# Odd quarters of the scores in a second bank while no expert block runs, and another order in the first down group

### What does this kernel compute?

```
x = x + attention(layernorm(x), ctx, ctx)     # softmax(q k / sqrt(32)) v
x = x + moe(layernorm(x))
# moe: top 2 of 8 logits, softmax over the 2; per expert
#      y = silu(x w1_gate) * (x w1_up);  out = y w2;  weighted sum over the 2
```

### What was edited?

While `fused` is false, odd quarters of the scores go to the first bank of `Y`, which no expert block uses then, and ScalarE reads them there. A score then waits for the exponentials of the quarter two before it, the last that read the same bank. In fused steps nothing of this changes.

In the first down group of a block, the 17 products come in another order: the two of the half tile, then high x high and high x low of the five whole tiles, then low x high of the five. The first of each tile waits for its weights and for the high part (`high`; the half tile for `low` as before), the low product of each tile for `low`. Later groups keep their order.

```diff
-                at_least(pe, n["exps"], b * 32 + (4 * kv + q))
-                pe.matmul(SC[:, :], KS[:, sp_, kv, tt * P:(tt + 1) * P],
+                at_least(pe, n["exps"], b * 32 + (4 * kv + q - (not fused)))
+                pe.matmul(SC[:, :] if fused or q % 2 == 0 else Y[:, 0, :], KS[:, sp_, kv, tt * P:(tt + 1) * P],
...
-                if g == 0 and (r == 0 or r % 3 == 2):
+                py, pw = ((0, 0), (0, 1))[r] if r < 2 else ((0, 0), (0, 1), (1, 0))[(r - 2) % 3]
+                if g == 0 and r >= 2:
+                    o = (r - 2) // 2 + 1 if r < 2 * IT else r - 2 * IT + 1
+                    py, pw = (0, r % 2) if r < 2 * IT else (1, 0)
+                if g == 0 and py + pw == 0:
                     pe.wait_ge(w2_in[FULL if o == 0 else o - 1], m * 16 + 16)
+                    pe.wait_ge(high if o else low, m * IT + (o + 1))
+                if g == 0 and py == 1:
                     pe.wait_ge(low, m * IT + (o + 1))
-                py, pw = ((0, 0), (0, 1))[r] if r < 2 else ((0, 0), (0, 1), (1, 0))[(r - 2) % 3]
...
-                act.activation(PF[:, q, :], SC[:, :], ACT.Exp, scale=escale[:, sp_:sp_ + 1])
-                act.activation(PH[:, kv % 2, h, tt, :], SC[:, :], ACT.Exp,
+                src = SC[:, :] if fused or q % 2 == 0 else Y[:, 0, :]
+                act.activation(PF[:, q, :], src, ACT.Exp, scale=escale[:, sp_:sp_ + 1])
+                act.activation(PH[:, kv % 2, h, tt, :], src, ACT.Exp,
```

More of the change, by code:

```diff
@@ L693, in values, with score @@
                 last.then_inc(n["pv"], 1)
-            def score(i, k, par, q):
+            def score(i, k, par, q, fused):
                 b, kv = scu(i, k)
@@ L911, in iteration @@
                 for k in range(8):
-                    score(i, k, par, 0)
+                    score(i, k, par, 0, fused)
                     turn_q(i, k, par, fused)
@@ L916, in iteration @@
                     experts(i, 8 * k + 1, par, fused)
-                    score(i, k, par, 1)
+                    score(i, k, par, 1, fused)
                     experts(i, 8 * k + 2, par, fused)
@@ L920, in iteration @@
                     experts(i, 8 * k + 3, par, fused)
-                    score(i, k, par, 2)
+                    score(i, k, par, 2, fused)
                     turn_k(i, k, fused)
@@ L931, in iteration @@
                     experts(i, 8 * k + 5, par, fused)
-                    score(i, k, par, 3)
+                    score(i, k, par, 3, fused)
                     turn_x(i, k, fused)
@@ L944, in _, with exps @@
             act.wait_ge(filled, 3)
-            def exps(i, k, par, q):
+            def exps(i, k, par, q, fused):
                 b, kv = scu(i, k)
@@ L1065, in iteration @@
                 for k in range(8):
-                    exps(i, k, par, 0)
+                    exps(i, k, par, 0, fused)
                     experts(i, 8 * k, par, fused)
@@ L1076, in iteration @@
                     experts(i, 8 * k + 1, par, fused)
-                    exps(i, k, par, 1)
+                    exps(i, k, par, 1, fused)
                     experts(i, 8 * k + 2, par, fused)
@@ L1089, in iteration @@
                     experts(i, 8 * k + 3, par, fused)
-                    exps(i, k, par, 2)
+                    exps(i, k, par, 2, fused)
                     experts(i, 8 * k + 4, par, fused)
@@ L1093, in iteration @@
                     experts(i, 8 * k + 5, par, fused)
-                    exps(i, k, par, 3)
+                    exps(i, k, par, 3, fused)
                     experts(i, 8 * k + 6, par, fused)
```

### What does the profiler show before the change?

One profiled execution on the slowest core, in us unless ns is written; L12 is line 12 of the kernel. 1 busy time (PEld: TensorE's weight loads), 2 busy tenths in 40 slices (PEclk: granted clock), 3 DMA queues, 4 the chain that ended last, 5 costly groups with the idle time before them and its releaser, 6 DMA issues. The chain is left out here.

```text
span 9385.3 us, 218436 instructions
## 1 busy us (share of the span) xinstructions
PE 8541.4 (91%) x75588; PEld 5030.2 (54%) x75588; DVE 6143.3 (65%) x12065; ACT 4576.0 (49%) x7066; POOL 3732.8 (40%) x4974
## 2 busy tenths in 40 slices
PE   4466669999999999999999999999999999899999
PEld 3333345555555555555555555555555555477777
DVE  7888887677777766776777767777766775222222
ACT  3466665555555555555555555555555554111111
POOL 0055554444444444444444444444444444111111
PEclk7656669999999999999999999999999999999999
DMA  9942135444445454444554444445554454466665
GB/s 366 344 176 103 51 99 149 137 141 139 140 145 147 143 146 137 144 138 137 147 147 142 143 135 144 141 138 147 147 143 142 137 144 138 130 247 242 242 246 188
DMA packets 477436, 1504.27 MB, mean 160 GB/s; under 512 B 94856, under 2 KB 115336, under 8 KB 476304
## 3 DMA queue, kind: packets, MB, share of 16 engines
q1 hardware_dynamic: 383280, 1203.45, 38.1%
q0 software_dynamic: 93152, 287.65, 12.7%
HBM read 1103.63 MB, written 407.16 MB: 161 GB/s over the span
## 5 line engine op out<-in xcount | busy, mean ns | idle before, releaser
L872 PE MATMUL e_y<-e_xt,e_w 128*128 128x512 f16 x14520 | 3518.7, 380 | 0.9 <-DMA e_w<-w_parts 0.9
L958 ACT ACTIVATE a_p<-a_sc,a_escale 128x512 f32<-128x512 f32 x2048 | 1408.2, 688 | 2289.1 <-PE a_sc L705 2213.9
L1185 POOL TENSOR_TENSOR a_pl<-a_p,a_ph 128x512 f16<-128x512 f32 x1024 | 1284.1, 1254 | 2755.3 <-ACT a_ph L959 2755.2
L1351 DVE TENSOR_REDUCE a_nmax<-a_mx 128x2 f32<-128x512 f32 x2048 | 1405.7, 687 | 1112.0 <-PE a_mx L722 1100.3
L872 PEld LDWEIGHTS e_y<-e_xt,e_w 128*128 128x128 f16 x14520 | 1372.6, 97 | 1369.7 <-issue 13.2
L893 PE MATMUL e_y<-e_w,e_yt 128*128 128x512 f16 x7480 | 1863.1, 379 | 41.4 <-DVE e_yt L1514 41.4
L959 ACT ACTIVATE a_ph<-a_sc,a_escale 128x512 f16<-128x512 f32 x2048 | 1397.2, 682 | 0.0
L705 PE MATMUL a_sc<-a_qs,a_ks 128*128 128x512 f16 x2048 | 839.9, 410 | 286.3 <-ACT a_ph L959 257.8
L893 PEld LDWEIGHTS e_y<-e_w,e_yt 128*128 128x128 f16 x7480 | 695.0, 97 | 698.0 <-issue 65.3
L722 PE MATMUL a_mx<-a_ks,a_qs 96*128 96x256 f16 x4096 | 854.9, 293 | 110.5 <-DVE a_nmax L1351 109.0
L1365 DVE COPY a_qs<-a_tr 64x1024 f16<-64x1024 f16 (+1 forms) x1024 | 702.8, 686 | 180.6 <-issue 83.7
(11 more groups left out here) (207 smaller groups left out, 11132.8 us busy)
## 6 DMA issues: line engine op xcount, KB each, us to landing
e_w<-w_parts SPq DMA_DIRECT2D x935, 512.0 KB, 3.4
h_w<-w_parts SPq DMA_DIRECT2D x425, 512.0 KB, 6.5
w_parts<-w_parts SPq DMA_DIRECT2D x136, 512.0 KB, 4.8
a_x<-in_x SPq DMA_DIRECT2D x64, 1024.0 KB, 5.0
a_xres<-in_x SPq DMA_DIRECT2D x64, 1024.0 KB, 7.5
out<-a_xres SPq DMA_DIRECT2D x64, 1024.0 KB, 7.9
xn_parts<-a_xhl SPq DMA_DIRECT2D x64, 1024.0 KB
xn_parts<-e_xg SPq DMA_DIRECT2D x56, 1024.0 KB, 13.5
```

Of the source, the lines that this page charges most:

```text
L872: last = pe.matmul(Y[:, bank, :], w1r[:, t % RING, h, pw, :], xT[:, px, h, :], start=r == 0, stop=r == 3 * HT - 1)
L958: act.activation(PF[:, q, :], SC[:, :], ACT.Exp, scale=escale[:, sp_:sp_ + 1])
L1185: pool.tensor_tensor(PL[:, kv % 2, q // 2, q % 2, :], PF[:, q, :], PH[:, kv % 2, q // 2, q % 2, :], ALU.subtract).then_inc(n["p_low"], 1)
L1351: dve.reduce_max(nmax[:, half, kv * G + 2 * gp:kv * G + 2 * gp + 2], MX[:, q % 2, :, :], AX.X, negate=True).then_inc(n["maxed"], 1)
```

### How fast was the old version?

| | |
|---|---|
| median of 3 runs | 9381.87 us |
| profiled execution | 9387.04 us |
| its span, first to last instruction | 9385.3 us |
| TensorE busy | 8541.4 us (91%) |
| VectorE busy | 6143.3 us (65%) |
| ScalarE busy | 4576.0 us (49%) |
| GpSimd busy | 3732.8 us (40%) |
| first score of a step, last exponential of step 11 | 467.1 us, 1283.6 us |

### What happened to the run time?

Change in run time: -0.76%.

The changed kernel takes 9313.47 us (median; 9305.12 to 9314.60) against 9381.08 before in the same runs: a ratio of 0.9924, with a 95% interval of 0.9911 to 0.9936. That is 68 us less; 9318 was forecast, 63 less.

What follows compares the result with a forecast made beforehand. VectorE was busiest in the first 817 us, TensorE bound the later blocks. Profiled 9387.0 us minus 42 and 22 gave 9323, and 9318 after the median's 5.2 us offset; range 9280 to 9358, the forecast's own 9293 to 9345.

Steps and rivals of the forecast that it cites:

- Two stages, two sums: Score stage without blocks (817 us, VectorE busiest) and block stage (bound by TensorE) need separate sums: 42 and 22 us.
- Part 1: Score stage: the second bank for odd quarters lets scores skip the previous quarter's exponentials, saving 42 us.
- The walked k: One k of eight in a score-stage step, followed with the new waits: gains 2.9 of 4.06 us idle time.
- the rise that I had left in the range: Score stage: the granted clock of 0.59 could rise as TensorE works more closely; not priced in the sum.
- my 4.1: Gain forecast for each score-stage step, in us, over 10.1 steps giving 42 us.
- the other seven: Remaining k's of a score-stage step: a quarter of their 4.9 us of idle time goes, 1.2 us.
- Given back at the DMAs, 4 us: Score stage: rows of maxima from SP's queue land no earlier, so three or four steps lose about 1 us each.
- Query copies, 4 us: Score stage: a third of VectorE's 11.4 us wait for turned queries before copying them goes, 4 us.
- Part 2: First down group in 51 blocks: one product instead of three behind the low-part wait, 0.43 us each, 22 us.
- VectorE bounds the first stage.: Score stage without blocks: VectorE taken as the busiest engine, 699 of 817 us, 86%.
- rival B: Score stage: VectorE bounds it by itself, only one k of eight gains, 12 us; total 9348 us, chance 0.13.

Runs made afterwards that it cites:

- e1: Changed kernel with the first down group back in its old order, second bank kept; 9335.53 us, ratio 0.9950 to the kernel before.
- e2: Kernel before with only the new order of the first down group, all scores in one bank; 9357.95 us, ratio 0.9971.
- e3: Changed kernel with GpSimd's low part of the queries moved behind two of its additions in steps with a block; 9286.39 us, 15 us gain expected.
- e11: Changed kernel with GpSimd's low part of the queries moved later and the first down group in its old order; 9291.58 us, ratio 0.9897.
- e8: Changed kernel with GpSimd making quarter 2's low products in steps without a block and its query low part moved in block steps; 9296.19 us.

### Why was the prediction right?

- **Two stages, two sums.** Shown by e1 and e2: what each part gives is found in its own stage, and they add.
- **Part 1, 42 us.** Measured 45 in the stage. The walked k gave 3.6 us for 2.9. Counted from the end of the low product before, score 2 came 3.1 us earlier, where 2.9 was forecast. From score 2 to score 3 took 3.18 us for 3.51, and from score 3 to the last low product 1.71 for 1.92: the walk had kept these two, and they are shorter by 0.54. Before, the granted clock there was 0.50 up to 1038 us, the lower of its two levels (1.2 GHz), and it rose to 1.00 (2.4 GHz) by 1040, after TensorE had been busy throughout from 1036; after, it was 1.00 throughout, and scores took 0.38 to 0.39 us for 0.59 to 0.61. That is the rise that I had left in the range; over the stage it went from 0.59 to 0.67, and no run tells how much of the 45 us is its share.
- **That 42 met 45 is in part luck.** The step of the earlier trace rows gained 4.2 us for my 4.1, but 3.6 of them in the one k and 0.6, not 1.2, in the other seven. From start to start of the same VectorE instruction, the seven late steps of the stage went from a mean of 80.6 to 77.2 us, 3.4 for my 4.1, while two early ones (from 507 and 584 us, 76.7 and 73.3 us long) took 71.0 and 66.9, 5.7 and 6.4 less. Why the early ones gained more is open.
- **Given back at the DMAs, 4 us.** Waits of scores for rows of maxima grew from 7.9 to 12.2 us.
- **Query copies, 4 us.** Their wait for the turn fell from 11.4 to 4.7 us, by 6.7.
- **Part 2, 22 us.** The mechanism was right, its size was the term that was off: 30 us in the blocks. The term was 2 x 0.215 a block, with product 16 still starting at 4087.80, 0.15 us behind the end of the last low part as product 14 had the earlier trace rows. It started 0.05 us behind that end (4031.24 and 4029.31 + 1.88), which no row had shown. So from product 0 to product 16 the group took 4.87 us before and 4.35 after, 0.43 + 0.09 = 0.52 less. 0.52 x 51 = 27 us, as far apart as the means of kernels with the old and the new order; the other 3 are no more than such kernels differ by among themselves.
- **Why e3 gained more than its 15 us.** Where a whole wait goes, the rows show it too short: a product is given as 0.38 us long, but the next could start 0.215 after it, so a wait shown as 0.29 costs 0.45, and 0.45 x 51 = 23; measured 22. The 0.81 of the old order costs 0.97 in the same way, 50 us in 51 blocks; without the new order, moving GpSimd's operation took 45 off (e11 against e1).
- **"VectorE bounds the first stage."** Half right. Adding and taking away VectorE's work moves the stage by half and by a third of it. The busy share alone would have pointed to rival B, 9348.

### What carries over to other kernels?

Where the busiest engine is idle for a seventh of a stage, find the repeated piece in which the idle time lies and walk that piece through with the new waits, with its own durations; the busy share says only how far it can go. Before reordering a consumer around a late producer, see why the producer is late: here GpSimd held a VectorE operation for 1.1 us, and moving GpSimd's gave more in the blocks (45 us) than the new order (30), which then was worth nothing. A wait on TensorE that goes as a whole is priced from start to start of its products and not by the idle time in its row.

### What did the runs show that I had not expected?

- An operation of 0.17 us on VectorE became 1.18 us because GpSimd's began at the same moment; where it had ended 0.07 us before GpSimd's began (4014.43 and 4014.50 in e3), it cost nothing. A change elsewhere that shifts one engine by a quarter of a microsecond can so cost a loss in every second block: the 28 blocks without the way back took 43 us more in e8 than in e3.
- An edit confined to the stage without blocks came with 25 us less in the blocks, and the traces show GpSimd coming back late in the loop and VectorE's chain there running before it instead of beside it: a multiplication of 128x8 took 0.17 us for 2.8. The whole chain was short in 13 of 23 blocks. The two kernels with this edit vary more from run to run (35 and 26 us) than the others do; that the number of such blocks differs from run to run would explain it, but only one run of each was traced.
